# Group norms, pixel distances and a Winograd bottleneck on 8 cores: a new instruction order on every engine

### Which function is being tuned?

```python
def layer0(f):                               # on _gn(x), per sample; K=1024 channels, S=14*14
    f = f.reshape(B, K, S)
    sq = sum(f * f, axis=1)
    G = einsum('bks,bkt->bst', f, f)         # Gram matrix of the 196 pixels
    d2 = maximum(sq[:, :, None] + sq[:, None, :] - 2 * G, 0)
    D_ = sqrt(d2) * gauss_dist
    D = D_ / sum(D_, axis=1).reshape(B, S, 1)
    M = ones(S, 1) / S; M = D @ M            # repeated until the mean change is < 1e-4
    return M.reshape(B, 1, 14, 14) * feature

def layer1(x):                               # on _gn(x): 1024 -> 256 -> 256 -> 1024 channels
    h = bn1((conv1x1(x, w1) + 1) ** 2)
    h = bn2((conv3x3(h, w2) + 1) ** 2)
    h = bn3((conv1x1(h, w3) + 1) ** 2)
    return h + x

x = x + layer0(_gn(x))
x = x + layer1(_gn(x))                       # _gn: group norm, 32 groups, no affine
```

### What was edited?

- Each engine's queue is listed anew, operation by operation, for the start, for the middle quads and for the last quad. conv1 of the second pair takes the other two PSUM banks; conv2 and conv3 pieces are in another order, and the first pieces of a pair's conv3 stand in the same period as its conv2.
- The second batch norm is no longer applied to conv2's output. Its scale is multiplied into w3 when w3 is split; its shift becomes `bias_3`, a product of raw w3 and the shift plus the 1 of the square, which ScalarE adds in conv3's square.
- The clamped squared distances and their roots stay in PSUM; only the damped result goes to SBUF.
- The Winograd points of a quad's second pair are made on VectorE, those of the first pair stay on GpSimd. The low parts of w1 and w3 are made on VectorE, not on GpSimd. The high part of w1 comes before the first two samples' normalization on ScalarE.

```diff
 # ScalarE
+            def w3_hi_of(k):
+                act.wait_ge(w3_loaded, 16)
+                if k == 0:
+                    act.wait_ge(bn_chain, 9)
+                nc.scalar.activation(w3[0][:, k].rearrange("p j o -> p (j o)"), w3_raw[:, k * C:(k + 1) * C],
+                                     ACT.Identity, scale=bn_scale[:, MC + k:MC + k + 1]).then_inc(w3_hi, 1)
...
             def square2(q, m):
...
-                nc.scalar.activation(y2[:, m], y2[:, m], ACT.Identity, bias=bn_shift[:, MC + m:MC + m + 1],
-                                     scale=bn_scale[:, MC + m:MC + m + 1]).then_inc(affine_2, 1)
...
             def square3(t, j):
-                nc.scalar.activation(at, at, ACT.Square, bias=1.0).then_inc(squared_3, 1)
+                nc.scalar.activation(at, at, ACT.Square, bias=bias_3[:, j:j + 1]).then_inc(squared_3, 1)
...
             def root_d(n):
-                nc.scalar.activation(d0[:, s], d0[:, s], ACT.Sqrt, bias=sq[:, s, 0:1], scale=-1.0)
-                nc.scalar.activation(d1[:, s], d1[:, s], ACT.Sqrt, bias=sq[0:S1, s, 1:2], scale=-1.0
-                                     ).then_inc(rooted, 1)
+                for at, of in gram_parts(s):
+                    last = nc.scalar.activation(at, at, ACT.Sqrt, bias=of, scale=-1.0)
+                last.then_inc(rooted, 1)
 # VectorE
+            def w1_lo_of():
+                dve.wait_ge(w1_hi, 1)
+                nc.vector.tensor_tensor(w1[1][:, :, :], w1_raw.rearrange("p (j o) -> p j o", j=CJ),
+                                        w1[0][:, :, :].bitcast(F32), ALU.subtract).then_inc(w1_lo, 1)
+            def w3_lo_of(k):
+                dve.wait_ge(w3_hi, k + 1)
+                nc.vector.scalar_tensor_tensor(w3[1][:, k].rearrange("p j o -> p (j o)"), w3_raw[:, k * C:(k + 1) * C],
+                                               bn_scale[:, MC + k:MC + k + 1],
+                                               w3[0][:, k].rearrange("p j o -> p (j o)").bitcast(F32),
+                                               ALU.mult, ALU.subtract).then_inc(w3_lo, 1)
+            def v_of(t, k):
+                dve.wait_ge(affine_1, 2 * t + k + 1)
+                dve.wait_ge(v_lo, 2 * (t - 1) + k + 1)
+                for to, one, other, op in v_terms(k):
+                    last = nc.vector.tensor_tensor(to, one, other, op)
+                last.then_inc(v_made[1], 1)
...
 # GpSimd, start
-            pool.wait_ge(w1_hi, 1)
-            low_part(w1[1]..., w1_raw, ..., W1).then_inc(w1_lo, 1)
...
+            constants_of()
+            w2_points_of(0)
+            w2_points_of(1)
+            w2_lo_of(0)
+            w2_lo_of(1)
+            edges_of()
+            v_of(0, 0)
+            v_of(0, 1)
+            u_terms_of(0)
+            u_of(0)
+            u_of(1)
...
 # TensorE, middle quads
             def period(q):
+                t, n = 2 * q, 4 * q
+                conv3(t - 2, 2, [0])
+                conv3(t - 2, 2, [1])
+                conv3(t - 2, 3, [1])
+                conv3(t - 2, 4)
+                add_rows(n + 2)
+                conv3(t - 2, 5)
+                conv3(t - 2, 7)
+                conv3(t - 2, 6)
+                gram(n + 3)
+                sum_rows(n + 2)
+                conv3(t - 1, 0)
+                add_rows(n + 3)
+                conv3(t - 1, 1)
+                conv1(t, 0, True)
+                sum_rows(n + 3)
+                spread_m(n + 2)
...
+                sum_group(1, t + 1)
+                sum_group(0, t + 2)
+                conv3(t - 1, 7)
+                conv3(t - 1, 6)
+                conv3(t - 1, 4)
+                conv3(t - 1, 5)
+                gram(n + 4)
+                conv1(t + 1, 0, True)
+                conv1(t + 1, 0, False)
+                add_rows(n + 4)
...
+                conv2(q, 3, 1, 1)
+                gram(n + 6)
+                conv3(t, 0, [0])
+                conv3(t, 3, [0])
+                conv3(t, 1, [0])
+                conv3(t, 0, [1])
+                conv3(t, 1, [1])
```

More of the change, by code:

```diff
@@ L164, in bank_plan @@
                 a, b, c, d = order
-                turn = (c, d, a, b) if q < quads else (a, b, c, d)
+                if q:
+                    for pair, js in ((2 * q - 2, range(CJ)), (2 * q - 1, range(CJ // 2))):
+                        for j in js:
+                            take(("conv3", pair, j), order[j % BANKS])
                 if q < quads:
@@ L168, in bank_plan @@
                     take(("conv1", 2 * q, 1), b)
[L169 to L177, removed]
+                if q:
+                    turn = (c, d, a, b) if q < quads else order
+                    for j in range(CJ // 2, CJ):
                         take(("conv3", 2 * q - 1, j), turn[j % BANKS])
                 if q < quads:
+                    take(("conv1", 2 * q + 1, 0), c)
+                    take(("conv1", 2 * q + 1, 1), d)
                     for point, banks in ((1, (a, b)), (2, (c, d)), (0, (a, b)), (3, (c, d))):
@@ L438, in _, with period @@
[L438 to L445, removed]
+                after(pool, h2_lo, t - 1 + k)
+                for to, one, other, op in v_terms(k):
+                    last = nc.gpsimd.tensor_tensor(to, one, other, op)
+                last.then_inc(v_made[0], 1)
+            def period(q):
+                t, n = 2 * q, 4 * q
+                u_of(n)
+                u_of(n + 1)
+                v_of(t, 0)
+                v_of(t, 1)
+                u_terms_of(t + 1)
+                u_of(n + 2)
+                u_of(n + 3)
+                u_terms_of(t + 2)
@@ new lines, in _ @@
+            constants_of()
[9 more added lines that the diff above has]
+            u_of(1)
+            u_terms_of(1)
+            u_of(2)
+            u_of(3)
+            u_terms_of(2)
+            for q in range(1, quads - 1):
+                period(q)
+            v_of(6, 0)
+            v_of(6, 1)
+            u_of(12)
@@ L447, in _ @@
+            u_of(13)
+            u_terms_of(7)
+            u_of(14)
+            u_of(15)
         @block.scalar
@@ L655, in _ @@
             center(0, 3)
+            f1_of(3)
             square_of_x1(0)
-            f1_of(3)
+            w2_hi_of(1)
             square_of_x1(1)
+            root_d(2)
+            root_d(3)
+            gain_of(2)
+            gain_of(3)
+            w3_hi_of(0)
             root_var(1, 0)
             center(1, 0)
-            for half in range(2):
-                f2_hi_of(0, half)
-                f2_hi_of(1, half)
-            w2_hi_of(0)
-            w2_hi_of(1)
-            for q in range(quads):
-                period(q)
@@ L668, in _ @@
-            for t in range(pairs - 2, pairs):
-                for j in range(CJ):
-                    square3(t, j)
+            f2_hi_of(0, 0)
+            f2_hi_of(1, 0)
+            f2_hi_of(0, 1)
+            square_of_x1(2)
+            f2_hi_of(1, 1)
+            w3_hi_of(1)
+            square_of_x1(3)
+            root_var(0, 2)
+            center(0, 4)
+            root_var(1, 1)
+            center(0, 5)
+            f1_of(4)
+            square1(0, 0)
+            f2_hi_of(2)
+            f2_hi_of(3)
@@ new lines, in _ @@
+            f1_of(5)
+            v_hi_of(0, 0)
+            square1(0, 1)
+            square1(1, 0)
+            v_hi_of(0, 1)
+            v_hi_of(1, 0)
+            square1(1, 1)
+            v_hi_of(1, 1)
+            root_d(4)
+            copy_point_2(0, 0)
+            root_d(5)
+            copy_point_2(0, 1)
+            center(0, 6)
+            gain_of(4)
+            center(0, 7)
+            root_var(0, 3)
+            gain_of(5)
+            square_of_x1(4)
+            f1_of(6)
@@ new lines, in _ @@
+            square_of_x1(5)
+            square2(0, 0)
+            root_var(1, 2)
+            square2(0, 1)
+            f1_of(7)
+            square3(0, 0)
+            square3(0, 1)
+            square3(0, 2)
+            square3(0, 3)
+            f2_hi_of(4)
+            square3(0, 4)
+            for q in range(1, quads - 1):
+                period(q)
+            square3(4, 5)
+            square3(4, 6)
+            square3(4, 7)
+            root_d(14)
+            f2_hi_of(13)
+            square3(5, 0)
@@ new lines, in _ @@
+            root_d(15)
+            square3(5, 1)
+            gain_of(14)
+            gain_of(15)
+            square_of_x1(14)
+            square_of_x1(15)
+            square3(5, 2)
+            root_var(1, 7)
+            square3(5, 3)
+            square1(6, 0)
+            f2_hi_of(14)
+            square1(6, 1)
+            square3(5, 4)
+            f2_hi_of(15)
+            square3(5, 5)
+            square3(5, 6)
+            v_hi_of(6, 0)
+            v_hi_of(6, 1)
+            square1(7, 0)
@@ new lines, in _ @@
+            v_hi_of(7, 0)
+            square1(7, 1)
+            square3(5, 7)
+            v_hi_of(7, 1)
+            copy_point_2(3, 0)
+            copy_point_2(3, 1)
+            square2(3, 0)
+            square2(3, 1)
```

(396 more changed lines are left out.)

440 lines of the change are left out of this document (169 added, 271 removed).

### What does the profiler show before the change?

One profiled execution on the slowest core, in us unless ns is written; L12 is line 12 of the kernel. 1 busy time (PEld: TensorE's weight loads), 2 busy tenths in 40 slices (PEclk: granted clock), 3 DMA queues, 4 the chain that ended last, 5 costly groups with the idle time before them and its releaser, 6 DMA issues.

```text
span 490.6 us, 5902 instructions; the slowest of 8 cores (480.7 to 490.6 us)
## 1 busy us (share of the span) xinstructions
PE 384.5 (78%) x2160; PEld 371.8 (76%) x2160; DVE 261.4 (53%) x676; ACT 214.1 (44%) x296; POOL 151.7 (31%) x266
## 2 busy tenths in 40 slices
PE   0854965491996988887988978797979888799986
PEld 0844954491996978776987977696979888699976
DVE  4574527633237474877156655956175656921244
ACT  1513852522424654544414745725217727531253
POOL 0292086188500001907300004718000015437000
PEclk9965766566787879998897989997989988999999
DMA  7720004020000000144300000173100000311015
GB/s 207 260 98 0 0 21 175 23 103 30 0 1 0 1 0 2 65 158 169 134 1 1 1 0 1 65 250 145 66 0 1 0 2 1 131 67 67 0 64 199
DMA packets 8668, 30.81 MB, mean 63 GB/s; under 512 B 832, under 2 KB 2240, under 8 KB 8128
## 3 DMA queue, kind: packets, MB, share of 16 engines
q1 hardware_dynamic: 8640, 30.44, 17.7%
HBM read 17.59 MB, written 12.85 MB: 62 GB/s over the span
## 4 chain that ended last, share of the span: by engine, by line
PE 39%; issue 23%; DVE 19%; ACT 10%; POOL 6%; DMA 2%; SPq 0%; POOLq 0%; DVEq 0%; ACTq 0%
PE conv_ps L1115 17%; PE gram_ps L1028 6%; PE conv_ps L1133 4%; PE conv_ps L1086 3%; DVE x_ring L872 3%; PE conv_ps L1094 3%; DVE pieces L703 3%; DVE fb_lo L771 2%; PE gram_ps L1031 2%; POOL v_raw L415 2%; ACT square_dump L507 2%; DMA x_ring<-x 2%; DVE x_ring L728 1%; DVE x_ring L881 1%; POOL x_ring L374 1%
## 5 line engine op out<-in xcount | busy, mean ns | idle before, releaser
L1115 PE MATMUL conv_ps<-v,w_hi 128*128 128x364 f32 (+1 forms) x384 | 111.9, 376 | 0.3 <-DVE x_ring L872 0.3
L415 POOL TENSOR_TENSOR v_raw<-h 128x392 f32<-128x392 f32 x16 | 16.4, 1027 | 242.5 <-ACT h L523 242.5
L1133 PE MATMUL conv_ps<-h,w_hi 128*128 128x392 f32 x256 | 69.6, 353 | 13.3 <-DVE x_ring L872 10.9
L1115 PEld LDWEIGHTS conv_ps<-v,w_hi 128*128 128x128 f32 x384 | 78.6, 217 | 0.6 <-DVE x_ring L872 0.6
L374 POOL TENSOR_SCALAR x_ring<-x_ring,u_scale,u_shift 128x196 f32<-128x196 f32 x128 | 72.4, 579 | 0.8
L1115 PE MATMUL conv_ps<-v,w_lo 128*128 128x364 f32 (+1 forms) x192 | 70.4, 367 | 0.0
L1133 PEld LDWEIGHTS conv_ps<-h,w_hi 128*128 128x128 f32 x256 | 45.9, 191 | 18.6 <-DVE x_ring L872 15.9
L1028 PE MATMUL gram_ps<-fa 128*128 128x196 f32 x224 | 45.3, 361 | 2.1 <-ACT fa L468 2.1
L382 POOL TENSOR_TENSOR w_lo<-x_ring,w_hi 128x256 fp32r<-128x256 f32 x40 | 27.8, 734 | 54.1 <-ACT w_hi L559 23.1
L872 DVE SCALAR_TENSOR_TENSOR x_ring<-conv_ps,bn_scale,x_ring 128x392 f32<-128x392 f32 x64 | 37.9, 617 | 11.4 <-ACT conv_ps L555 11.4
L1133 PE MATMUL conv_ps<-h,w_lo 128*128 128x392 f32 x128 | 43.8, 342 | 0.0
(11 more groups left out here) (115 smaller groups left out, 702.2 us busy)
## 6 DMA issues: line engine op xcount, KB each, us to landing
x_ring<-x SPq DMA_DIRECT2D x14, 784.0 KB, 6.0
out<-x_ring SPq DMA_DIRECT2D x14, 784.0 KB, 3.5
x_ring<-weights SPq DMA_DIRECT2D x2, 1152.0 KB, 11.3
x_ring<-weights SPq DMA_DIRECT2D x2, 1024.0 KB, 7.4
x_ring<-x SPq DMA_DIRECT2D x4, 392.0 KB, 6.7
out<-x_ring SPq DMA_DIRECT2D x4, 392.0 KB, 2.5
const<-consts SPq DMA_DIRECT2D x1, 132.0 KB, 8.0
const<-consts SPq DMA_DIRECT2D x1, 64.0 KB, 6.3
```

What stands on the lines that cost most here:

```text
L415: nc.gpsimd.tensor_tensor(v_raw[:, k, 2:4].rearrange("p i (y c) -> p y i c", c=ROW), rows[:, 0:TILES], rows[:, 1:TILES + 1], ALU.subtract)
L1115: last = nc.tensor.matmul(to[:, :, 2 * left:2 * right], w2[w][:, k, of, dx, m * P:(m + 1) * P], rows[:, :, 2 * (left + dx - 1):2 * (right ...
L1133: last = nc.tensor.matmul(conv_ps[bank][:, 0:2 * S], w3[w][:, k, j], h2[:, t % 2, f, k], start=(k == 0 and i == 0), stop=(k == MC - 1 and ...
```

### What were the times without the change?

| | |
|---|---|
| time, median of 3 (lowest to highest) | 492.32 us (492.21 to 495.69) |
| the profiled execution's own time | 492.64 us |
| its span on the slowest core (all cores) | 490.6 us (480.7 to 490.6) |
| TensorE (matmul) busy | 384.5 us, 78%, 2160 matmuls |
| VectorE busy | 261.4 us, 53%, 676 instructions |
| ScalarE busy | 214.1 us, 44%, 296 |
| GpSimd busy | 151.7 us, 31%, 266 |
| chain that ended last, by engine | TensorE 39%, issue 23%, VectorE 19%, ScalarE 10%, GpSimd 6%, DMA 2% |
| granted TensorE clock, slowest core (all cores) | 0.855 (0.855 to 0.900) |

### Did it help?

Change in run time: -21.1%.

The changed kernel took 396.81 us (median of 4, 388.85 to 406.17) against 493.47 us before on the same chip: a ratio of 0.789 (95% interval 0.783 to 0.795). The profiled execution took 390.31 us with a span of 388.5 us on its slowest core.

What follows compares the result with a forecast made beforehand. TensorE's in-order queue and its waits were taken to set the end. From 492.3 us, subtracting 23 (start), 28 (three quads) and 2 (folded norm) gave 439 us; the prediction was 438 us, range 412 to 466.

Steps and rivals of the forecast that it cites:

- The first conv2 near 98 us: Start: first conv2 moves from 121.61 us to near 98 us, 23 us saved, with work taken off GpSimd.
- Waits shrink by a third, 5 us in a quad: Each quad: norm and distance work stands under conv3 and conv2 pieces, so TensorE's 15.8 us of waiting shrinks 5 us.
- A fuller TensorE keeps more of its clock, 4 us in a quad: Each quad: a fuller TensorE keeps more of its clock, saving 4 us.
- 97 us per quad, 438 us in all: Quads fall from 106.4 to 97 us, 28 us over three; whole kernel predicted at 438 us.
- The folded norm saves about 2 us at the end: Last quad: folding the second norm into conv3 takes 1.05 us, twice per quad, off the conv2-conv3 chain; about 2 us.
- VectorE's added work, some 20 us, falls into idle time: VectorE: added points and weight splits, some 20 us in all, fit its idle time, as it is busy 53.42 of 90 us.
- The other side, orders that block and quads of 116 us: Fixed orders block and starve TensorE: quads 116 us, start 105 us, about 503 us in all; chance of slower 0.05.

### Why was the prediction right in direction and its gain far too small?

Main cause. The gain comes from the order of the queues, and hardly from the work that was moved or removed. With the new order alone and every piece of moved work put back, the ratio to the kernel before was 0.793, against 0.788 for the whole change on the same chip: about 98% of the gain (0.2074 of 0.2125, by the unrounded ratios, whose intervals overlap). With the moved work alone in the old order it was 0.975 (0.960 to 0.990) on another chip, and its quads were no shorter than before. Order here means the queues of all engines and the bank plan together; which of them carries how much was not measured, except for one place in TensorE's queue.

What the order does. TensorE waits in queue order for chains that run through the other engines: moments of a norm, damped distances, conv2's points. In a quad of the old order it stood idle for 17.0 of 106.9 us; in the new order other matmuls stand in those places, 0.9 us are left, and a quad of the same matmuls takes 82.2 us. One place shows it: with one Gram matrix (about 3.65 us) put ahead of conv1's last block instead of behind it, TensorE waited 2.46 us for the normalized sample and 3.20 us for the points, and the quad took 89.9 us.

Point by point:

- *The first conv2 near 98 us, by GpSimd's shorter queue and the points on VectorE.* The number was right, 98.1 to 99.8 us, but by luck: the reason was not. With all that work back on GpSimd in the new order conv2 began at 98.9 us; with it moved in the old order, at 117.2 us on another chip. In the new order GpSimd was busy 50.3 us in the start with the work put back and 39.9 us without it, and conv2 began only 0.8 us apart. Which moves in the start's order made the gain (the early split of w1 is one of them) stays open.
- *Waits shrink by a third, 5 us in a quad.* The failed step. They fell by 16.1 us in the middle quad, practically all: from 17.0 to 0.9 us. I had listed the waits but not asked, for each, whether independent work was at hand. It was: a quad has four Gram matrices and 16 conv3 blocks, and where they stand now they waited 0.2 us in that quad, all of it one Gram matrix.
- *A fuller TensorE keeps more of its clock, 4 us in a quad.* Right mechanism, mis-sized: 8.6 us. With dummy matmuls in the waits of the old order the clock of the middle quad went from 0.92 to 1.00, and its real work took 81.3 us instead of 89.9. I had priced the work at full clock from the calmest 90 us, at 0.94, as 85 us; it is 81.3 us. That stretch holds 473 matmuls, and I scaled it by time; scaled to a quad's 530 matmuls the same row gives 76.64 x 0.94 x 530 / 473 = 80.7 us. Right behind the old waits the clock was at half: after a wait of 3.61 us the first conv2 blocks ran 5.58 us at a granted clock of 0.50, where the changed kernel, with no wait there, had 1.00, so 1.2 and 2.4 GHz (kernel before, then changed: 19 and 37 matmuls in about the same time):

```profile
231.22:236.80 5.58, 5.58 (x19) 5.58 (x19) 2.60 (x10) 3.87 (x4) 5.58 (x12) 0.50 0.41 125
```
```profile
182.59:188.00 5.41, 5.41 (x37) 5.37 (x36) 2.43 (x11) 1.45 (x3) 0.00 (x0) 1.00 0.48 196
```

  The Trainium skill ("TensorE: Matmul & The Clock Gate", Part 1) says that half rate is the default and activity releases it. The trace agrees.
- *97 us per quad, 438 us in all.* It was 80.0 us on average ((339.75 - 99.77) / 3), so the three stages came out 51 us shorter than the sum said; that is the whole error, and the start and the end were off by under 2 us each.
- *The folded norm saves about 2 us at the end.* About right: with the norm, points and low parts all put back the end took 50.48 us, and 48.67 us with the whole change. Only the sum of these moves was measured, not the fold by itself.
- *VectorE's added work, some 20 us, falls into idle time.* Right in the new order: 62.35 and 62.84 us busy in a middle quad. The 20 us were too many; net of all changes VectorE's busy time rose from 261.4 to 269.1 us. In the old order the added work seems to have cost a little: there points stand ahead of statistics on VectorE's queue, TensorE's wait for the moments was 4.63 us and not 3.61, and the quad 109.1 us and not 106.9, on different chips.
- *The other side, orders that block and quads of 116 us.* Didn't happen: in the quads TensorE was idle for 0.9 to 1.2 us each. That it can is shown by the misplaced Gram matrix, which cost 16.7 us in all with two moves.

### What carries over to other kernels?

When one engine has in-order work for most of the span, add up its work at full clock by stage, matmul by matmul (here 81.3 us of a 106.9 us quad): the new order came within 0.9 us of that sum, so forecast from it and from whether each wait has independent work to stand in front of it, not by a share of the waits. Idle TensorE time was paid twice here, as waiting and then as half clock, 16.1 and 8.6 us in the middle quad. Moving work between engines gave 2.4 us in the new order and the order nearly all the rest, so try the order first.

### What did the hardware show that was not expected?

- On one chip the new order with the moved work put back ran a quad at a granted clock of 0.81 with TensorE busy 92.18 of 92.62 us, and the same kernel on another chip held 1.00 in every stage from the first conv2 on. It was not that kernel alone: the old order with dummy matmuls in its waits, on the first of these chips, had 0.81 in its first quad too, with TensorE busy 116.60 of 118.96 us, and 1.00 in the next. The Trainium skill ("TensorE: Matmul & The Clock Gate", Part 1) tells of a current limit of 13/16 clock that holds while three or more cores of a die run dense matmuls. The 0.81 fits that ratio, but no row here names what set it, and the limit did not hold while the load lasted: the order alone went on at 0.96 with TensorE busy 82.64 of 83.55 us, and all eight cores of the changed kernel ran at mean clocks of 0.967 to 0.979, the slowest at 1.00 in its three stages between conv2s.
- ScalarE's square of 128x392 in PSUM takes 556 ns with a per-channel bias from a tile (changed kernel) and 478 ns with the constant 1 (new order, moved work put back), so this part of the fold costs:

```profile
L586 ACT ACTIVATE conv_ps<-conv_ps,bias 128x392 f32<-128x392 f32 x64 | 34.8, 556 | 22.0 <-PE conv_ps L1413 21.8
```
```profile
L602 ACT ACTIVATE conv_ps<-conv_ps 128x392 f32<-128x392 f32 x64 | 29.9, 478 | 24.7 <-PE conv_ps L1413 24.5
```

- VectorE's product with a sum (the damping, 128x196) shows a mean of 673 ns with both operands in SBUF and of 351 ns with the root in PSUM (kernel before, then changed). That is not the price of one operation: the medians are 362 and 350 ns. A single one of the 16 in the kernel before took 5.28 us, in the start, while GpSimd was working on low parts and points, and TensorE waited 5.90 us for its result. With the root in PSUM none took over 0.37 us, also in the old order; with both in SBUF in the new order the longest took 0.80 us. What held the long one was not tested.

```profile
L811 DVE CUSTOM_DVE_ANT_0 d<-d,const 128x196 f32<-128x196 f32 x16 | 10.8, 673 | 18.9 <-ACT d L489 18.9
...
76.81 5.28 DVE d L811
```
```profile
L967 DVE CUSTOM_DVE_ANT_0 d<-gram_ps,const 128x196 f32<-128x196 f32 x16 | 5.6, 351 | 0.8 <-ACT gram_ps L521 0.7
```
